# In the last pass, the final add of the ten kept steps on GpSimd (Pool) instead of VectorE

## The edit

The final add of a kept step is left out of VectorE's turn. Pool does it, behind its power of the step three later in the same turn of its own loop, once VectorE has scaled the step. It signals on a semaphore of its own, for which the store of a kept step waits; the old semaphore now counts the 39 loaded steps alone, and the waits on it are renumbered.

```diff
--- before.py
+++ after.py
@@ -1604,6 +1604,7 @@
             normed2_done = sem("u_normed2")
             scaled = sem("u_scaled")
             result = sem("u_result")
+            result_of_pool = sem("u_result_of_pool")
             TURN, OUT = 0, 2
 
             with nc.Block(no_gpsimd_drain=True) as block:
@@ -1635,14 +1636,17 @@
                         if n < FIRST_KEPT:
                             i = number(j)
                             if i >= 4:
-                                sp.wait_ge(result, places[i - 4] + 1)
+                                sp.wait_ge(result, i - 3)
                             for a, b in pieces(n):
                                 sp.dma_start(by_tile(x1_rows[a:b, i % 4, :], T), rows_of(x1_kept, n, a, b))\
                                     .then_inc(x1_in[i % 4], 16)
 
                     def store(j):
                         n, s = order[j], j % 4
-                        sp.wait_ge(result, j + 1)
+                        if n < FIRST_KEPT:
+                            sp.wait_ge(result, number(j) + 1)
+                        else:
+                            sp.wait_ge(result_of_pool, n - FIRST_KEPT + 1)
                         for a, b in pieces(n):
                             sp.dma_start(rows_of(out, n, a, b), by_tile(results[s][a:b, :], T)).then_inc(stored[s], 16)
 
@@ -1652,13 +1656,23 @@
 
                 @block.gpsimd
                 def _(pool):
-                    for j in range(STEPS):
+                    def power(j):
                         s = j % 2
                         pool.wait_ge(var2_done, j + 1)
                         if j >= 2:
                             pool.wait_ge(normed2_done, 2 * (j - 1))
                         pool.tensor_tensor(rstd2[:, s, :], var_eps2[:, s, :], minus_half[:, :], ALU.pow)\
                             .then_inc(rstd2_done, 1)
+
+                    def finish(j):
+
+                        p = lines(order[j])
+                        if order[j] >= FIRST_KEPT:
+                            pool.wait_ge(scaled, j + 1)
+                            pool.tensor_tensor(results[j % 4][0:p, :], results[j % 4][0:p, :],
+                                               x1_of(j)[0:p, :], ALU.add).then_inc(result_of_pool, 1)
+
+                    ticks(STEPS, (3, power), (6, finish))
 
                 @block.vector
                 def _(dve):
@@ -1721,13 +1735,14 @@
                         nc.vector.tensor_tensor(v, v, per_column(lng[0:p, :], p, T), ALU.mult).then_inc(scaled, 1)
 
                     def finish(j):
+
                         p = lines(order[j])
-                        dve.wait_ge(scaled, j + 1)
                         if order[j] < FIRST_KEPT:
+                            dve.wait_ge(scaled, j + 1)
                             i = number(j)
                             dve.wait_ge(x1_in[i % 4], landed(loads_of, i, 4))
-                        nc.vector.tensor_tensor(results[j % 4][0:p, :], results[j % 4][0:p, :],
-                                                x1_of(j)[0:p, :], ALU.add).then_inc(result, 1)
+                            nc.vector.tensor_tensor(results[j % 4][0:p, :], results[j % 4][0:p, :],
+                                                    x1_of(j)[0:p, :], ALU.add).then_inc(result, 1)
 
                     def step(new, old, last):
                         if old is not None:
```

## What the kernel has to compute

```python
h = jnp.maximum(_layernorm(x), 0.0)
x = x + _L0_gnn_ref(h, ...)                 # x1
h = jnp.maximum(_layernorm(x), 0.0)
# _L1_gnn_ref(h, ...):
edge_input = jnp.concatenate([h[src], edge_attr], axis=-1)
messages = _gelu(edge_input @ mW1 + mb1) @ mW2 + mb2
gates = jax.nn.sigmoid(_gelu(edge_input @ gW1 + gb1) @ gW2 + gb2)
aggregated = jax.ops.segment_sum(messages * gates, dst, num_segments=N)
update = _gelu(jnp.concatenate([h, aggregated], axis=-1) @ uW1 + ub1) @ uW2 + ub2
g = h + update
mu = jnp.mean(g, axis=-1, keepdims=True)
var = jnp.mean(jnp.square(g - mu), axis=-1, keepdims=True)
out = x + (g - mu) * jax.lax.rsqrt(var + 1e-05) * ln_g + ln_b
```

## Where the time went without the edit

| | before |
|---|---|
| time, median of 3 runs | 1855.68 us (1854.18 to 1861.93) |
| profiled execution, time | 1854.2 us |
| its span | 1852.5 us |
| busy: PE, VectorE, ScalarE, Pool | 77%, 63%, 54%, 70% |
| mean granted TensorE clock | 0.884 of full |
| last pass | about 1600 us to the end |

### One profiled run, no edit

How to read it: one execution, slowest core, us unless ns; L and a number is a source line. 1 busy time by engine, 2 the same in 40 slices (tenths; PEclk the granted TensorE clock), 3 DMA queues, 4 the chain that set the end, 5 groups by cost and what they waited for, 6 DMA issues and landing times. The chain is left out here.

```text
span 1852.5 us, 30895 instructions
## 1 busy us (share of the span) xinstructions
PE 1433.5 (77%) x8976; PEld 1159.1 (63%) x8976; DVE 1160.9 (63%) x5423; ACT 1003.8 (54%) x2550; POOL 1296.5 (70%) x1240
## 2 busy tenths in 40 slices
PE   3676888876748888777777479988988886788885
PEld 1555777765626766665665257777776775677774
DVE  3555777755514333233323189999998895499998
ACT  1555777754502222222222068878887773377776
POOL 5776777777777777777777777777777773344443
PEclk8777988886879889888888699999999997799998
DMA  8999999953349999986675257887887851489996
GB/s 238 245 262 271 289 250 254 256 152 106 94 144 294 315 298 314 306 245 212 202 218 153 62 168 255 276 273 256 263 270 254 256 171 61 182 321 369 371 367 233
DMA packets 377535, 441.09 MB, mean 238 GB/s; under 512 B 258876, under 2 KB 284732, under 8 KB 377304
## 3 DMA queue, kind: packets, MB, share of 16 engines
q1 hardware_dynamic: 332276, 358.42, 63.0%
q0 software_dynamic: 43936, 77.19, 14.2%
q10 hardware_dynamic: 1156, 3.50, 0.6%
HBM read 248.87 MB, written 193.42 MB: 239 GB/s over the span
## 5 line engine op out<-in xcount | busy, mean ns | idle before, releaser
L487 POOL DMA_INDIRECT third<-work,row_i x196 | 196.6, 1003 | 91.0 <-issue 57.9
L487 POOL DMA_INDIRECT first<-work,half_i x196 | 196.8, 1004 | 64.2 <-issue 58.2
L487 POOL DMA_INDIRECT second<-work,half_i x196 | 199.1, 1016 | 59.7 <-issue 58.5
L482 POOL DMA_INDIRECT work<-first,src_i x196 | 196.5, 1003 | 62.5 <-issue 58.5
L482 POOL DMA_INDIRECT work<-second,src_i x196 | 192.2, 981 | 62.3 <-issue 58.5
L456 PE MATMUL psum<-ones,ident 128*128 128x512 f32 x350 | 173.2, 643 | 57.5 <-DVE work L1217 26.0
L774 ACT ACTIVATE work<-work,shift,rstd 128x96 f32<-128x96 f32 (+1 forms) x392 | 150.2, 456 | 117.6 <-DVE shift L743 117.5
L1660 POOL TENSOR_TENSOR rstd<-var_eps,minus_half 128x8 f32<-128x8 f32 x49 | 112.0, 2286 | 134.8 <-DVE var_eps L1704 130.0
L475 DVE SCALAR_TENSOR_TENSOR aggs<-follows,aggs,psum 97x128 f32<-97x128 uint8 x585 | 197.3, 337 | 1.7 <-PE psum L845 0.9
L967 DVE TENSOR_TENSOR work<-work 128x192 f32<-128x192 f32 x98 | 30.9, 356 | 221.9 <-DMA work<-first,src_i 221.9
L482 POOL DMA_INDIRECT same<-in_x,src_i x128 | 128.7, 1006 | 47.1 <-issue 38.4
(11 more groups left out here) (146 smaller groups left out, 3843.1 us busy)
## 6 DMA issues: line engine op xcount, KB each, us to landing
work<-in_x SPq DMA_DIRECT2D x96, 384.0 KB
work<-first SPq DMA_DIRECT2D x48, 768.0 KB
work<-second SPq DMA_DIRECT2D x39, 768.0 KB
first<-fill SPq DMA_DIRECT2D x25, 750.0 KB
second<-fill SPq DMA_DIRECT2D x25, 750.0 KB
third<-zeros SPq DMA_DIRECT2D x25, 750.0 KB
first<-work SPq DMA_DIRECT2D x48, 384.0 KB
second<-work SPq DMA_DIRECT2D x48, 384.0 KB
```

The source lines that it names most:

```text
L482: pool.indirect_dma_start(to[:, k, :], None, table, at).then_inc(done, 16)
L487: pool.indirect_dma_start(table, at, of[:, k, :], None).then_inc(done, 16)
```

## Timing with the edit

The edit cost 0.69% of the run time.

The kernel after took 1869.15 us (median of 4 runs, 1867.64 to 1872.68), against 1854.93 us for the kernel before in the same comparison (4 runs, 1851.83 to 1861.93). The ratio is 1.0069, 95% interval 1.0042 to 1.0096: slower by 8 to 18 us.

A forecast was written before the change was run, and what follows sets the result against it. VectorE and DMA, both nearly full, were taken to bound the last pass. A 1.2 us gain against about 3 us of held small steps gave between 1.2 us less and 2 us more: 1857 us, range 1853 to 1874.

The forecast's parts named there:

- likeliest case: Last pass: between 1.2 us less and 2 us more in sum, 1857 us; within 0.5% of before, chance 0.70.
- slower case: Last pass: Pool's add starts just ahead of the shift, which waits 1.8 us; 17 us in all, 1872.5 us; chance 0.27, shared.
- the sum behind 1857 us: Ten kept turns: 1.2 us gained, about 3 us lost to held small steps; between 1.2 us less and 2 us more.
- Full engines: Last pass, 1650 to 1800 us: VectorE busy 147.82 of 150 us, DMA share 0.99 at 370 GB/s, both nearly full.
- The gain: VectorE's kept turn: the shift then waits for pow, so 0.12 us shorter a turn, ten of them 1.2 us.
- Pool's add: Pool, behind pow: estimated at 1.8 us from six times a 293 ns select; fits in about 2.3 us between pows.
- What is held while it runs: VectorE's small steps on the moments, held to the end of Pool's add: about 0.3 us a turn, 3 us in all.
- The strongest other side: Pool's add, just ahead of the shift, holds it 1.8 us: 1.7 a turn, 1872.5 us; 0.27 together with a slower add.
- a slower add: Pool's add taking over 3 us, each us above about 2.3 paid once a kept turn; shares the chance of 0.27.
- The store's wait: Store of a kept step: its later start is covered by four result buffers, so nothing was added for it.

## Afterwards

### Why the prediction's range was right and its likeliest case wrong

The prediction gave 1857 us as the likeliest case, no real change, with a range of 1853 to 1874. The kernel after took 1869.15 us: in the range, but 12 us above the likeliest case, and near the slower case (1872.5 us) that it described. It gave a chance of 0.28 to a loss of over 0.5%; the ratio was 1.0069 (1.0042 to 1.0096). The range holds only because that slower case was drawn into it; the sum behind 1857 us had the held instruction wrong.

Some words first. A kept step is one of the ten steps whose arrays stayed in on-chip memory, and a kept turn is the turn of VectorE's loop in which Pool's add replaces VectorE's. pow is Pool's power of 128x8 that gives `rstd`. The shift is VectorE's small instruction of 128x8 that reads `total` and `rstd`; behind it VectorE takes the statistics from PSUM and then does small steps on their moments, of which `total` is the first.

The main cause: Pool's add of 128x768 lasts 1.80 us, reads on-chip memory and begins 0.06 us ahead of VectorE's shift, which waits for the same pow and reads two operands there. The shift, of 8 columns, is held to the end of the add: 1.76 instead of 0.15 us, in each of the ten kept steps. The turn of VectorE's loop, which sets the pace of the pass, goes from 4.70 to 6.17 us nine times and from 2.56 to 4.15 once; with one long turn of the kernel before gone, that is the 13.7 us by which the last pass grew. The time rose from 1854.93 to 1869.15 us. With the same add started only behind the shift, the shift took 0.17 us, `total` was held instead for 0.45 us, and the kernel took 1860.63 us; with a constant written by Pool for 1.75 us in place of the add, which reads nothing, nothing was held, and the kernel took 1854.87 us. (In the comparison of these two the kernel before took 1855.18 us.)

Point by point:

- Full engines: the prediction read that VectorE and the DMA engines are both nearly full in the last pass, so that work taken from VectorE comes back only in part. That held: with the ten adds left out on both engines, some 9.5 us of VectorE's work gone, the kernel took 1856.39 us, 0.9985 to 1.0023 of before.
- The gain: it said that a kept turn gets only 0.12 us shorter, as the shift then waits for pow. The turn without any add measured 4.58 instead of 4.70 us, just that. Whether its total of 1.2 us reached the end stays open, as it is smaller than that interval. In the one profiled execution it did not: three turns waited for a result buffer that a store had yet to free (6.21, 6.35 and 5.39 us instead of 4.70) where the kernel before had one of 5.88, and the last pass was 1.6 us longer. The prediction took nothing off for such turns.
- Pool's add: estimated at 1.8 us from six times a select of 128x128, measured at 1.80. That it came out so exactly is luck: the select is another operation, and six times its time counts six times what does not grow with the columns (Pool's constant writes before took 97 ns for one column, 210 for 128 and 312 for 250). The add fits between two pows, as was said: in the kernel after, the pow behind it still waits 2.11 us for VectorE. Pool's capacity was never the trouble: with Pool writing for 1.75 us at the same place a kept turn took 4.58 us, as with no add at all.
- What is held while it runs: this is the step that failed. In its sum the prediction took the small steps on the moments, behind the statistics, for what might be held, 0.3 us a turn and 3 in all, and so forecast 1857 us. It gave the shift no hold there. But shift and add are released by the same event, the end of pow, and Pool's add started first, by 0.06 to 0.07 us in all ten. The held instruction was the shift, for 1.6 us. When the add was moved behind the shift, the trace showed what the sum had described: `total` took 0.62 instead of 0.17 us, and the turn 5.03 us.
- The strongest other side: it described this mechanism in full, with 1.7 us a turn and 1872.5 us, at a chance of 0.27 that it shared with a slower add. The size was nearly right; a turn lost 1.47 us. Of the 1.80 us of the add, 0.06 had passed when the shift came, and the 0.17 us that it takes unheld in such a turn lie within its 1.76 us, so it ended 1.59 us later, less 0.12. The evidence weighed against it, that VectorE's 0.95 us adds run undisturbed beside pow, was of a pow that reads 8 columns, and did not carry over to an add that reads 768.
- The store's wait: the prediction called it covered. SyncE's queue did wait for Pool's result, 43.7 us in 10 waits. But with an add on Pool that no store waits for, which took 1.46 us as it read one array twice, the shift was still held 1.42 us, a kept turn took 5.84 us and the kernel 1862.97 us (ratio 1.0025 to 1.0065), so this wait is not the main cause.

The Trainium skill, "SBUF — State Buffer", section "Who interferes with whom", says that a VectorE instruction with two inputs there contends with a GpSimd one that reads there, and not with one that only writes. Four kinds of lines agree: the shift and `total` were held beside the add, the statistics from PSUM were not (1.41 us beside it), and nothing was held beside the constant write. No run here puts a VectorE instruction with a single input in on-chip memory beside the add. The same section of the Trainium skill says that whichever starts first blocks the other fully. The adds near the end of the run with Pool's add behind the shift agree: Pool's took 2.39 instead of 1.79 us behind VectorE's scale, and VectorE's took 2.44 instead of 0.96 us behind Pool's. One pair does not agree, and there the measurement decides: pow also reads two operands in on-chip memory and lasts 2.28 us, yet VectorE's add of 128x768 that began 0.7 us behind pow's start kept its 0.95 us. The Trainium skill, "GPSIMD Engine Reference", section on elementwise cycle accounting, puts a two-operand fp32 add of 2048 columns at 1.96 times VectorE's time; here, with 768 columns, it was 1.80 to 0.945 us, 1.9 times.

### What to carry to other kernels

When work is moved to Pool, look at what VectorE does in the very stretch in which Pool will read on-chip memory, and above all at what is released by the same event: a tiny VectorE instruction with two on-chip operands can be held for the whole length of Pool's. Put Pool's long reading instruction where VectorE reads PSUM, with a wait if need be: that took the hold from 1.6 to 0.45 us here, and the kernel from 1869.15 to 1860.63 us, still 3 to 9 us above the kernel before. And before moving anything, count what the lightened turn waits for next: the 0.95 us add was worth 0.12 us a turn, and in sum nothing measurable.

### What was not expected of the hardware

- An add on Pool of a tensor to itself took 1.46 us, of two different tensors 1.80 us, both 128x768 fp32. Why was not tested.
- A pow on Pool of 128x8 took 2.28 us, more than an add of 96 times as many elements, and VectorE's two-operand operations beside it kept their 0.95 us. So it is not enough to hold VectorE that an instruction of Pool with operands in on-chip memory is under way. It may be that only the time in which Pool reads them counts, which would be short for eight columns; no run tested this.
